# Twelve ones products of a slot in three groups, and a z tile placed earlier

## The diff under test

Eight ones products of q and k at the end of a slot become two functions, `q_sums` and `k_sums`. The four products of the heads' outputs (`square_sums`) move up between `phase2` of the second batch and the second transposes of v, those of q go between the second z tile and `phase7`, and those of k stay at the end, behind `phase3`. The first z tile moves from behind `phase1` and `project_out` to ahead of both.

```diff
--- before.py
+++ after.py
@@ -465,16 +465,23 @@
                         wait(pe, kq_cv, it, 1)
                     project(bank[0], wkq, 1 - ct, it).then_inc(kq_pe.sem, 1)
 
-                def kq_sums(it, z_before):
-                    if not it.live:
-                        return
-                    wait(pe, kq_sq, it, 2)
+                def q_sums(it, z_before):
+                    if not it.live:
+                        return
+                    wait(pe, kq_sq, it, 1)
+                    wait(pe, kq_cv, it, 2)
                     if z_before.live:
                         wait(pe, z_ev, z_before, 1)
-                    for ct, sq in ((0, junk[:, :]), (1, cbuf[:, 0, :, :].rearrange("p b t -> p (b t)"))):
-                        for i in range(4):
-                            ins = mm(bank[0][:, 4 * ct + i:4 * ct + i + 1], sq[:, i * P:(i + 1) * P], onesc[:, :],
-                                     start=True, stop=True)
+                    for i in range(4):
+                        mm(bank[0][:, i:i + 1], junk[:, i * P:(i + 1) * P], onesc[:, :], start=True, stop=True)
+
+                def k_sums(it):
+                    if not it.live:
+                        return
+                    wait(pe, kq_sq, it, 2)
+                    for i in range(4):
+                        ins = mm(bank[0][:, 4 + i:5 + i], cbuf[:, 0, i // 2, (i % 2) * P:(i % 2 + 1) * P], onesc[:, :],
+                                 start=True, stop=True)
                     ins.then_inc(kq_ss.sem, 1)
 
                 def v_tile(it, vt):
@@ -656,19 +663,21 @@
                     v_tile(i1, 1)
 
                     phase5(it, 0)
+                    z_tile(it, 0)
                     phase1(it, 1)
                     project_out(before, 1)
-                    z_tile(it, 0)
 
                     phase6(it, 0)
                     phase2(it, 1)
+                    square_sums(before, it)
                     v_transpose(i1, 1)
                     z_tile(it, 1)
 
+                    q_sums(i3, it)
                     phase7(it, 0)
                     phase3(it, 1)
-                    square_sums(before, it)
-                    kq_sums(i3, it)
+                    k_sums(i3)
+
 
                 first = Item(0, 0)
                 pe.wait_ge(s_pool0, 1)
@@ -684,7 +693,8 @@
                 kq_tile(first, 1)
                 gate_transposes()
                 pe.wait_ge(s_pool0, 2)
-                kq_sums(first, Item(-1, 1))
+                q_sums(first, Item(-1, 1))
+                k_sums(first)
                 pe.wait_ge(s_tg, 1)
 
                 run_stream(slot)
```

More of the change, by code:

```diff
@@ L466, in kq_tile @@
                     project(bank[0], wkq, 1 - ct, it).then_inc(kq_pe.sem, 1)
-                def kq_sums(it, z_before):
+                def q_sums(it, z_before):
[3 more added lines that the diff above has]
+                    wait(pe, kq_cv, it, 2)
+                    if z_before.live:
+                        wait(pe, z_ev, z_before, 1)
+                    for i in range(4):
+                        mm(bank[0][:, i:i + 1], junk[:, i * P:(i + 1) * P], onesc[:, :], start=True, stop=True)
+                def k_sums(it):
                     if not it.live:
@@ L471, in kq_sums @@
                     wait(pe, kq_sq, it, 2)
-                    if z_before.live:
-                        wait(pe, z_ev, z_before, 1)
-                    for ct, sq in ((0, junk[:, :]), (1, cbuf[:, 0, :, :].rearrange("p b t -> p (b t)"))):
-                        for i in range(4):
-                            ins = mm(bank[0][:, 4 * ct + i:4 * ct + i + 1], sq[:, i * P:(i + 1) * P], onesc[:, :],
-                                     start=True, stop=True)
+                    for i in range(4):
+                        ins = mm(bank[0][:, 4 + i:5 + i], cbuf[:, 0, i // 2, (i % 2) * P:(i % 2 + 1) * P], onesc[:, :],
+                                 start=True, stop=True)
                     ins.then_inc(kq_ss.sem, 1)
```

## What the kernel has to compute

```python
qkvz = jnp.einsum('bsh,ph->bsp', x, W_qkvz)          # q, k, v, z
mixed = jax.nn.silu(conv(concat(q, k, v)))           # 4 taps, causal
q = q * lax.rsqrt(jnp.sum(q * q, axis=-1, keepdims=True) + EPS)
k = k * lax.rsqrt(jnp.sum(k * k, axis=-1, keepdims=True) + EPS)
def step(state, ts):                                 # scan over the 256 positions
    q_t, k_t, v_t, g_t, b_t = ts
    state = state * g_t[..., None, None]
    kv_mem = jnp.einsum('bhk,bhkv->bhv', k_t, state)
    delta = b_t[..., None] * (v_t - kv_mem)
    state = state + jnp.einsum('bhk,bhv->bhkv', k_t, delta)
    return (state, jnp.einsum('bhk,bhkv->bhv', q_t, state))
core = core * lax.rsqrt(jnp.mean(core * core, axis=-1, keepdims=True) + EPS)
core = core * (1.0 + norm_w) * jax.nn.silu(z)
out = jnp.einsum('bsv,hv->bsh', core, W_out)
x = x + out
x = x + moe(layernorm(x))                            # 8 experts and a shared one
```

## The kernel as it stood

| | us |
|---|---|
| median of 3 runs (lowest, highest) | 2374.62 (2369.07, 2376.95) |
| the profiled execution, its own time | 2379.8 |
| its span | 2378.1 |
| TensorE (PE) busy | 2172.9, 91% |
| VectorE (DVE) busy | 1495.3, 63% |
| ScalarE (ACT) busy | 1248.6, 53% |
| GpSimd (POOL) busy | 1310.8, 55% |

### Its profile

The page is one execution under the profiler, slowest core; times in us unless marked ns, Lnnn a source line. Parts: engine busy times, 40 slices in busy tenths (PEclk is TensorE's granted clock), DMA queues, the critical chain, the costliest instruction groups (busy, mean ns, idle before and its releaser), DMA issues. The chain is left out here.

```text
span 2378.1 us, 42383 instructions
## 1 busy us (share of the span) xinstructions
PE 2172.9 (91%) x13240; PEld 1578.1 (66%) x13240; DVE 1495.3 (63%) x2867; ACT 1248.6 (53%) x2731; POOL 1310.8 (55%) x4301
## 2 busy tenths in 40 slices
PE   4689999999999999999999999999999999985894
PEld 2367767777667767767776776777776676764473
DVE  5566766666677666676676667666667666645211
ACT  3456555555555555555555655565555565532111
POOL 2566566656556655556656655665555665640202
PEclk8799999999999999999999999999999999987997
DMA  2222222222222122222222122222222221113124
GB/s 89 68 59 55 53 52 57 49 61 54 51 59 55 48 54 59 50 59 51 53 52 63 49 55 58 47 56 54 59 50 59 50 57 49 45 21 109 53 86 129
DMA packets 267710, 138.80 MB, mean 58 GB/s; under 512 B 215168, under 2 KB 233568, under 8 KB 267360
## 3 DMA queue, kind: packets, MB, share of 16 engines
q1 hardware_dynamic: 240368, 65.31, 12.4%
q10 hardware_dynamic: 25584, 66.59, 9.9%
q0 software_dynamic: 1536, 4.20, 0.5%
HBM read 110.62 MB, written 25.43 MB: 57 GB/s over the span
## 5 line engine op out<-in xcount | busy, mean ns | idle before, releaser
L1322 POOL TENSOR_TENSOR tmpL<-AL,XL 128x60 f32<-128x60 f32 (+24 forms) x1984 | 561.8, 283 | 613.2 <-DMA AL<-a_blocks 462.7
L1326 POOL TENSOR_TENSOR XL<-XL,tmpL 128x60 f32<-128x60 f32 (+24 forms) x1984 | 581.0, 293 | 155.3
L1066 DVE SCALAR_TENSOR_TENSOR cbuf<-bank,ckq,cbuf 128x510 f32<-128x510 f32 (+2 forms) x384 | 286.7, 747 | 92.7 <-ACT cbuf L808 82.3
L1066 DVE SCALAR_TENSOR_TENSOR cbuf<-bank,cv,cbuf 128x510 f32<-128x510 f32 (+2 forms) x384 | 286.4, 746 | 16.4 <-ACT cbuf L835 5.3
L629 PE MATMUL bank<-wo,zs 128*128 128x256 f32 x1024 | 248.4, 386 | 37.4 <-DVE zs L1131 37.3
L1173 DVE STREAM_TRANSPOSE X<-Y 32x256 f32<-32x256 f32 x192 | 83.3, 434 | 315.1 <-DMA Y<-x_blocks 311.0
L1061 DVE TENSOR_TENSOR AB<-E,bank 128x1024 f32<-128x1024 f32 (+1 forms) x256 | 231.8, 947 | 7.0 <-ACT E L778 5.8
L629 PEld LDWEIGHTS bank<-wo,zs 128*128 128x128 f32 x1024 | 185.7, 191 | 64.5 <-issue 44.1
L852 ACT ACTIVATE zs<-bank 128x512 f32<-128x512 f32 x128 | 76.4, 597 | 244.4 <-PE bank L430 244.4
L808 ACT ACTIVATE cbuf<-bank,ckq 128x512 f32<-128x512 f32 x128 | 88.0, 687 | 214.2 <-PE bank L430 213.3
L430 PE MATMUL bank<-xnT,wz 128*128 128x512 f16 (+1 forms) x816 | 199.4, 381 | 1.0 <-issue 1.0
(11 more groups left out here) (181 smaller groups left out, 4161.3 us busy)
## 6 DMA issues: line engine op xcount, KB each, us to landing
AL<-a_blocks ACTq DMA_DIRECT2D x64, 512.0 KB
GB<-g_rows ACTq DMA_DIRECT2D x63, 512.0 KB, 4.8
a_blocks<-AB SPq DMA_DIRECT2D x256, 32.0 KB, 1.6
x_blocks<-XL SPq DMA_DIRECT2D x64, 128.0 KB, 5.2
Y<-x_blocks SPq DMA_DIRECT2D x256, 32.0 KB, 2.1
AB<-in_W SPq DMA_DIRECT2D x12, 352.0 KB, 3.9
wst<-in_Wkq SPq DMA_DIRECT2D x16, 256.0 KB, 2.8
wst<-in_Wv SPq DMA_DIRECT2D x16, 256.0 KB, 2.5
```

The lines of the kernel that those rows point to most:

```text
L1066: ins = v_.scalar_tensor_tensor(out=c, in0=ps[:, :, 0:S - d], scalar=taps[:, 3 - d:4 - d], in1=c, op0=ALU.mult, op1=ALU.add)
L1322: g_.tensor_tensor(t, a_blk[:, j, j + 1:BLK].unsqueeze(1).to_broadcast([P, k, m]), XL[:, r, 0:k, j].unsqueeze(2).to_broadcast([P, k, m]), ...
L1326: ins = g_.tensor_tensor(o, o, t, ALU.subtract)
```

## Expected

The inverses' path was taken to bound the changed kernel at 30.6 us a slot: 2375 - 64 x 1.6 = 2272 us, plus about 20 us for slow loads and clock falls, giving 2292 us, range 2252 to 2345.

## Measured

Change in run time: -3.1%.

The kernel with the change takes 2299.45 us (median of 4 runs, 2298.28 to 2299.84), the kernel before on the same chip 2373.61 us (2369.07 to 2376.95): a ratio of 0.9688, with a 95% interval from 0.9671 to 0.9705. That is 74 us, or 1.16 us for each of the 64 slots.

The account below looks back on a forecast made before the run.

Parts of the forecast that it names:

- the terms for TensorE: TensorE alone, per slot: 2.3 us for the clock plus 1.1 us of covered waits, 3.4 us, a time near 2160 us.
- the fall of the granted clock: Behind the twelve ones products: clock 0.59 over 4.2 us, mean 0.93 over 400 us; three groups mostly keep it up.
- the waits ahead of the second batch's products: TensorE's waits of 0.49 and 0.59 us a slot, which 1.46 us of z products moved ahead should cover.
- the rule that a time at half speed costs half of it: TensorE's clock loss: time t costs t/2, so mean 0.93 costs about 0.07 x 32.2 = 2.3 us a slot.
- the inverses' path: Masked products to finished transposes, 49.2 us, starting 12.0 us in: two slots at least 61.2 us, 30.6 a slot.
- The addition of 20 us to that bound: On top of 2272 us: slower loads in some slots and clock falls while TensorE waits for the inverses, about 20 us.
- The slower outcome: Middle group makes a new narrow stretch, TensorE's slot-start wait keeps the old fall: near 2420 us; slower by over 0.3%: 0.06.
- 215 us of improvement: TensorE alone, without the inverses' path: 3.4 us a slot, about 215 us over 64 slots.

## Afterwards

### Why the prediction was right

The time was forecast at 2292 us, from 2252 to 2345, and is 2299.45 us; the reasons hold, with the terms for TensorE somewhat too large.

- **The clock is the cause of the gain.** The prediction read the fall of the granted clock as the work of the twelve ones products in one piece, and expected three groups to keep it up. In the steady part (400 to 1800 us) it went from 0.93 to 0.98. With the groups alone and the z tile in its old place the kernel takes 2301.67 us, the whole gain (ratio 0.9668, 0.9629 to 0.9708; whole change 0.9688, 0.9671 to 0.9705). That this is the clock and not a wait is shown with 15 of the 31 steps of GpSimd's inversion left out: the three groups then take the kernel from 2367.11 to 2240.98 us, while the waits ahead of the second batch's products stay (42.7 and 44.1 us in 1400) and the clock goes from 0.93 to 1.00. A busy engine didn't keep the clock: in the kernel before it was busy 4.20 of the 4.20 us behind the ones products, at 0.59. The Trainium skill, "TensorE: Matmul & The Clock Gate", section "What's actually happening", has the gate follow how busy the engine has recently been; here "busy" can't be the profile's busy time, since that was full both in the piece of ones products and behind it.
- **What the prediction had too large.** It took 2.3 us a slot for the clock, by the rule that a time at half speed costs half of it. With the 15 steps left out the groups gave 2.0 us (2367 to 2241 us over 64 slots). For a single fall the rule gives a little too much: the products from 1009.14 to 1013.30 us of the trace before took 4.16 us, and 2.54 us at full clock in the trace after, a loss of 1.6 us where that rule gives 1.7; in the trace after, a longer stretch at 0.50 took 5.92 us, 2.8 us more than the same products at full clock, where the rule gives 3.0. Where the rest of the 0.3 us went was not tried. The forecast time rests on the inverses' path and hardly on this term, so the error doesn't show in it.
- **The waits ahead of the second batch's products are covered, and were worth about what was said** (1.1 us a slot forecast for moving the z tile ahead of them; 0.95 us measured, 2241 to 2180 us on top of the groups), but only with the path of the inverses shortened by the same 15 steps. As the kernel stands, 43.1 us of these waits in 1400 us turned into 42.9 us of waits for the transposed inverses. Moving the z tile alone gave 2346.61 us (ratio 0.9857), and on top of the groups nothing that can be told from zero.
- **The path of the inverses caps the gain, as forecast.** From the masked products through DRAM, GpSimd and back to the transposes takes 48.8 us (forecast from the trace before: 49.2, where that trace has 48.7), it starts 12.1 us into a slot (forecast 12.0), and two slots can't be shorter than the sum, 60.9 us or 30.4 us a slot. The slots are 31.0 us on average. With 15 of the 31 steps of the inversion left out the changed kernel takes 2179.59 us and the one before 2367.11 us: the change is worth 187 us without the cap and 74 with it. TensorE alone was forecast at 2160 us; 2180 is what it measured, mostly because the clock and the two waits gave 2.0 + 0.95 and not 2.3 + 1.1 us a slot.
- **The addition of 20 us to that bound,** put down to slots with slower loads and to a clock that falls while TensorE waits, came to 27 us (2299 against 2272). Both are seen in the trace, their shares were not measured: the path took from 46.4 to 51.2 us from slot to slot, `phase0` waits 42.9 us in 36 of some 45 slots, and the slot that begins behind a wait of 2.11 us runs at 0.51 for 6.2 us. With the waits gone the clock is at 1.00 throughout. The Trainium skill, "TensorE: Matmul & The Clock Gate", section "HAM oscillation — how this bites in real kernels", describes waits that bring the clock down again and again; the trace agrees in that all 13 falls of six stretches stand at such a wait, but the waits here are 0.4 to 2.5 us long, where that section has 3 to 5 us.
- **The slower outcome didn't come.** It supposed that the middle group, beside transposes and 64-column products, makes a fall of its own while `phase0`'s new wait keeps the old one. The group makes none by itself: with the 15 steps left out and all three groups in place the mean clock from 400 to 1800 us is 1.00. Falls do stand at the new wait, but 13 of them where there were 31, and none with the wait gone.

### What to carry to other kernels

Look at the granted clock beside the busy share: a TensorE that is busy all the time with one-column products can lose its clock, and what paid here was to break such products into groups of about 1 us with other products between them. Before counting a gain on the leading engine, follow the second longest path across the slots it spans: here a path of 49.2 us that starts 13.7 us into a slot left 1.5 us free in two slots of 32.2 us, which told beforehand that 215 us of improvement would be cut to about 80. Two changes that each cover idle time don't add when the same path stands behind both; to see what each is worth, shorten that path in a test.

### What the runs showed that was not expected

- The place of the narrow products counts. With the 15 steps left out, the same piece of about 3 us brings the clock down in nearly every slot at the slot's end, beside 64-column products (33 falls in 1140 us), and less than half as often between products of 512 and 256 columns (14). Whether the neighbours' width is the reason was not tried by itself.
- A fall doesn't need a long wait. Behind the last group of ones products a wait of 2.11 us went with one, where in another slot a wait of 2.05 us left the next products at full speed (0.68 us for `phase0`, against 1.11). Others of the 13 falls stand at waits of 0.4 to 0.7 us.
- Leaving out 15 of the inversion's 31 steps took about 8.5 us a slot of work from GpSimd, but the path of the inverses became only 4 us shorter. In one slot the inverses were ready 6 us before SyncE sent them out, because its program sends the next item's blocks first.
- The order at the slot's end covers two things at once: without ones products between `phase3` and the next `phase0`, TensorE waits 0.56 us a slot for ScalarE's copy (24.8 us in 44 slots).
